# An attention recommender on one core: the order of work in the first and last loop bodies

## What was changed

The loads of Wq and Wk get a semaphore of their own, and their transposes wait for it alone; the transposes of `fw_rows` and `wv_sb` and ScalarE's copies of them stand behind the three weight products. The fill products stand in step 3 of body 0, behind the turning of the gathered rows. In body 0, step 2, the first values product and its copy stand ahead of the keys products. In the two last bodies VectorE makes the low part directly behind the centre, and the parts of the very last step (NI + 1, 3) are prepared in step 1, not 2. The first and second DNN layers are put into bodies NI and NI + 1 and use `keys_ps`; the third stands ahead of the final sums.

```diff
--- before.py
+++ after.py
@@ -162,6 +162,7 @@
         scores_ps = pb("scores_ps", [P, 512])
 
         loaded = sem("loaded")
+        qk_loaded = sem("qk_loaded")
         tail_loaded = sem("tail_loaded")
         x_loaded = sem("x_loaded")
         cst_loaded = sem("cst_loaded")
@@ -282,14 +283,22 @@
 
             return [] if k % L or isinstance(i, int) and i >= NI else [NSET // 2 * (k // L) + s for s in range(2)]
 
+        def prepared(i, k):
+
+
+            last = (NI + 1, L)
+            if (i, k) == (NI + 1, 1):
+                return last
+            return (NI + 1, 1) if (i, k) == (NI + 1, 2) else next_step(i, k)
+
         block = ctx.enter_context(nc.Block())
 
         @block.sync
         def _(sp):
             sp.dma_start(x_int[:], x_rows).then_inc(x_loaded, 16)
             sp.dma_start(cst[:], consts).then_inc(cst_loaded, 16)
-            sp.dma_start(wq_sb[:], Wq.rearrange("l e n -> e l n")).then_inc(loaded, 16)
-            sp.dma_start(wk_sb[:], Wk.rearrange("l e n -> e l n")).then_inc(loaded, 16)
+            sp.dma_start(wq_sb[:], Wq.rearrange("l e n -> e l n")).then_inc(qk_loaded, 16)
+            sp.dma_start(wk_sb[:], Wk.rearrange("l e n -> e l n")).then_inc(qk_loaded, 16)
             sp.dma_start(fw_rows[:], fw_v).then_inc(loaded, 16)
             sp.dma_start(wv_sb[:], Wv.rearrange("l e n -> e l n")).then_inc(loaded, 16)
             sp.dma_start(w1_sb[:], w1_v).then_inc(loaded, 16)
@@ -334,7 +343,7 @@
             sp.dma_start(out.rearrange("(c n) o -> c (n o)", n=CH), y[0:P:Q, :]).then_inc(stored, 16)
             sp.wait_ge(stored, 16)
 
-        N_LOADED = 16 * 6
+        N_LOADED = 16 * 4
         N_TAIL_LOADED = 16 * 4 * (P // HID)
 
         @block.gpsimd
@@ -539,21 +548,45 @@
                     mark_products(i, k)
                 if turns(i, k):
                     turn_rows(i, k)
+                if late and k == L:
+
+
+                    for _ in range(PAGE_FILL // 4):
+                        nc.tensor.matmul(fw_ps[0:Q, 2 * P:2 * P + 1], ident[:, 0:Q], ident[:, 0:1], start=True,
+                                         stop=True)
+                    for _ in range(PAGE_FILL % 4):
+                        pe.sem_inc(aligned, 1)
                 if k == NP - 1 and there(i, k):
                     dnn_product(i)
                 if k % L == 2 and there(i3, k3) and not late:
                     out_product(i3, k3)
+                if isinstance(i, int) and (i, k) == (NI, 2):
+
+                    pe.wait_ge(dnn_copied, 2 * NI)
+                    for n in range(B // CH):
+                        last = nc.tensor.matmul(keys_ps[n * Q:(n + 1) * Q, 1, 0, :], fold,
+                                                h1_part[:, n * CH:(n + 1) * CH], start=True, stop=True)
+                    last.then_inc(tail_pe, 1)
+                if isinstance(i, int) and (i, k) == (NI, 3):
+                    pe.wait_ge(h1_done, 1)
+                if isinstance(i, int) and (i, k) == (NI + 1, 0):
+                    pe.wait_ge(tail_loaded, N_TAIL_LOADED)
+                    nc.tensor.matmul(keys_ps[:, 1, 1, :], w2_blocks[:], h1[:], start=True, stop=True).then_inc(tail_pe, 1)
+                if late and k < L and there(i, k):
+                    values_product(i, k, 0)
                 if there(i, k) and not first:
                     pe.wait_ge(low_done[lay], count(i, k))
                     keys_product(i, k, 0)
                 if there(i, k):
                     if lay != LASTL and not late:
                         values_product(i, k, 0)
+                    if isinstance(i, int) and (i, k) == (NI + 1, 0):
+                        pe.wait_ge(h2_done, 1)
                     keys_product(i, k, 1)
                     if late and there(i3, k3):
                         out_ready(i3, k3)
                         out_product(i3, k3)
-                    if late and lay != LASTL:
+                    if late and k > L:
                         values_product(i, k, 0)
                     if lay != LASTL:
                         values_product(i, k, 1)
@@ -563,18 +596,10 @@
                 pe.wait_ge(x_float, c + 1)
                 nc.tensor.transpose(x_ps[c][:, 0:P], x_f[:, c, :], ident).then_inc(x_turned, 1)
 
-            pe.wait_ge(loaded, N_LOADED)
+            pe.wait_ge(qk_loaded, 16 * 2)
             for lay in range(L):
                 nc.tensor.transpose(w_ps[lay][:, 0:P], wq_sb[:, lay, :], ident)
                 nc.tensor.transpose(w_ps[lay][:, P:2 * P], wk_sb[:, lay, :], ident).then_inc(w_turned, 1)
-
-
-            for _ in range(PAGE_FILL // 4):
-                nc.tensor.matmul(fw_ps[0:Q, 2 * P:2 * P + 1], ident[:, 0:Q], ident[:, 0:1], start=True, stop=True)
-            for _ in range(PAGE_FILL % 4):
-                pe.sem_inc(aligned, 1)
-            nc.tensor.transpose(fw_ps[:, 0:F], fw_rows[:, :], ident[0:F, 0:F])
-            nc.tensor.transpose(fw_ps[:, P:2 * P], wv_sb[:, L - 1, :], ident).then_inc(fw_turned, 1)
 
             def make_m(lay):
                 pe.wait_ge(w_copied, lay + 1)
@@ -591,6 +616,9 @@
             pe.wait_ge(ids_ready, NG // P)
             make_m(1)
             make_m(2)
+            pe.wait_ge(loaded, N_LOADED)
+            nc.tensor.transpose(fw_ps[:, 0:F], fw_rows[:, :], ident[0:F, 0:F])
+            nc.tensor.transpose(fw_ps[:, P:2 * P], wv_sb[:, L - 1, :], ident).then_inc(fw_turned, 1)
             pe.wait_ge(fw_copied, 1)
             for h in range(H):
                 d = slice(h * DH, (h + 1) * DH)
@@ -614,18 +642,10 @@
             for i in range(NI, NI + LASTL):
                 for k in range(NP):
                     step(i, k)
-                    if i == NI + LASTL - 1 and k == 3:
-
-                        pe.wait_ge(residual_copied, 2 * NI)
-                        pe.wait_ge(dnn_copied, 2 * NI)
-                        for n in range(B // CH):
-                            last = nc.tensor.matmul(out_ps[n * Q:(n + 1) * Q, 0, :], fold,
-                                                    h1_part[:, n * CH:(n + 1) * CH], start=True, stop=True)
-                        last.then_inc(tail_pe, 1)
-            pe.wait_ge(tail_loaded, N_TAIL_LOADED)
-            pe.wait_ge(h1_done, 1)
-            pe.wait_ge(marks_copied, 2 * NI)
-            nc.tensor.matmul(out_ps[:, 1, :], w2_blocks[:], h1[:], start=True, stop=True).then_inc(tail_pe, 1)
+            pe.wait_ge(h2_done, 1)
+            pe.wait_ge(w3_done, 1)
+            pe.wait_ge(residual_copied, 2 * NI)
+            nc.tensor.matmul(out_ps[:, 0, :], w3_blocks[:], h2[:], start=True, stop=True).then_inc(tail_pe, 1)
             pe.wait_ge(quad_part_done, 1)
             pe.wait_ge(keys_copied[LASTL], 2 * NI)
             logit_ps = keys_ps[:, 0, 0, :].rearrange("p (n j q) -> p n j q", j=JT, q=QB)
@@ -635,9 +655,6 @@
                     n = min(per, B // PS - 2 - c * per)
                     nc.tensor.matmul(logit_ps[c * Q:(c + 1) * Q, 0:n, :, q], quad_sel[:, q, :],
                                      quad_part[:, c * per:c * per + n, :], start=True, stop=True)
-            pe.wait_ge(w3_done, 1)
-            pe.wait_ge(h2_done, 1)
-            nc.tensor.matmul(out_ps[:, 0, :], w3_blocks[:], h2[:], start=True, stop=True).then_inc(tail_pe, 1)
             pe.wait_ge(mark_part_done, 2 * NI)
             for q in range(QB):
                 for h in range(H + 1):
@@ -734,6 +751,7 @@
                     copy_values(i1, k1, 1)
                 if lay == LASTL and there(i, k):
                     copy_residual(i, k)
+                i2, k2 = prepared(i, k)
                 if there(i2, k2):
                     high_part(i2, k2)
                 if k == NP - 1 and there(i, k):
@@ -752,27 +770,36 @@
                     exponentials(i1, k1)
                 if lay == LASTL and there(i, k):
                     copy_marks(i, k)
+                if isinstance(i, int) and (i, k) == (NI, 2):
+                    act.wait_ge(tail_pe, 1)
+                    act.wait_ge(tail_loaded, N_TAIL_LOADED)
+                    nc.scalar.activation(h1[:], keys_ps[:, 1, 0, :], ACT.Relu, bias=b1_sb[:]).then_inc(h1_done, 1)
+                if isinstance(i, int) and (i, k) == (NI + 1, 0):
+                    act.wait_ge(tail_pe, 2)
+                    nc.scalar.activation(h2[:], keys_ps[:, 1, 1, :], ACT.Relu, bias=b2_sb[:]).then_inc(h2_done, 1)
                 for n, s in enumerate(turns(i, k)):
                     copy_rows(i, s, n)
+                if late and k < L and there(i, k):
+                    copy_values(i, k, 0)
                 if there(i, k) and not first:
                     copy_keys(i, k, 0)
                 if k % L == 2 and there(i, k) and not late:
                     copy_values(i, k, 0)
                 if there(i, k):
                     copy_keys(i, k, 1)
-                if late and lay != LASTL and there(i, k):
+                if late and k > L and there(i, k):
                     copy_values(i, k, 0)
 
             for lay in range(L):
```

(22 more changed lines are left out.)

## What the kernel has to compute

```python
e = emb_table[ids]                       # (2048, 24, 128)
att = e
for l in range(3):                       # 2 heads of 64
    Q, K, V = att @ Wq[l], att @ Wk[l], att @ Wv[l]      # split in heads
    scores = jnp.einsum('bhfd,bhgd->bhfg', Q, K)
    probs = jax.nn.softmax(scores, axis=-1)
    att = jnp.einsum('bhfg,bghd->bfhd', probs, V).reshape(B, F, E) + att
att_out = att.reshape(B, F * E) @ final_w
h = relu(e.reshape(B, F * E) @ W1 + b1)
h = relu(h @ W2 + b2)
return sigmoid(att_out + sigmoid(h @ W3 + b3))
```

## Baseline

| | |
|---|---|
| median of 3 runs | 1193.29 us |
| profiled execution: own time / span | 1194.98 / 1193.2 us |
| TensorE matmul busy | 1148.6 us (96%) |
| VectorE, ScalarE, GpSimd busy | 76%, 75%, 36% |
| mean granted clock of the core | 0.988 |
| first weight transpose on TensorE (L568), behind the load of `b_sb` | 9.80 us |
| last instruction of the chain (`y`, L801) starts | 1190.36 us |

### One profiled run, no edit

The page is one execution under the profiler, slowest core; times in us unless marked ns, Lnnn a source line. Parts: engine busy times, 40 slices in busy tenths (PEclk is TensorE's granted clock), DMA queues, the critical chain, the costliest instruction groups (busy, mean ns, idle before and its releaser), DMA issues.

```text
span 1193.2 us, 64917 instructions
## 1 busy us (share of the span) xinstructions
PE 1148.6 (96%) x28469; PEld 1042.0 (87%) x28469; DVE 904.2 (76%) x1693; ACT 890.4 (75%) x1459; POOL 424.6 (36%) x424
## 2 busy tenths in 40 slices
PE   5789999999999999999999999999999999999985
PEld 4688899999999999999999999999999999999974
DVE  2367777787887778788777888877788887778864
ACT  2567777877877787787778778878877887887753
POOL 6433424433433443343334334334433433442000
PEclk9899999999999999999999999999999999999988
DMA  3122212212221221222122122212212221221110
GB/s 81 48 52 51 59 45 53 59 46 53 57 55 46 53 59 44 54 58 55 46 53 58 45 53 59 53 48 53 57 46 53 59 53 48 53 57 44 29 27 10
DMA packets 42687, 60.67 MB, mean 51 GB/s; under 512 B 18432, under 2 KB 20120, under 8 KB 42652
## 3 DMA queue, kind: packets, MB, share of 16 engines
q1 hardware_dynamic: 30364, 34.96, 11.6%
q0 software_dynamic: 12288, 25.19, 8.3%
HBM read 26.53 MB, written 0.01 MB: 22 GB/s over the span
## 4 chain that ended last, share of the span: by engine, by line
PE 94%; DVE 2%; issue 1%; DMA 1%; SPq 1%; ACT 1%; ACTq 0%
PE keys_ps L472 36%; PE values_ps L497 20%; PE scores_ps L422 13%; PE out_ps L399 12%; PE out_ps L512 4%; PE values_ps L452 3%; PE out_ps L440 2%; PE values_ps L464 2%; SPq L320 1%; DMA blocks<-probsT 1%; DMA b_sb<-in_L_rec_b_dram 0%; DVE low L839 0%; PE keys_ps L573 0%; DVE probsT L858 0%; DVE input L823 0%
## 5 line engine op out<-in xcount | busy, mean ns | idle before, releaser
L352 POOL DMA_INDIRECT rows<-in_L_rec_emb_table_dram,ids_now x384 | 416.2, 1084 | 609.9 <-PE out_ps L512 510.1
L697 ACT COPY keys<-keys_ps 128x768 f32<-128x768 f32 x384 | 304.6, 803 | 102.0 <-PE keys_ps L472 82.5
L497 PE MATMUL values_ps<-wv_sb,input 128*128 128x128 f32 x2048 | 278.3, 279 | 2.3 <-ACT values L669 2.2
L497 PEld LDWEIGHTS values_ps<-wv_sb,input 128*128 128x128 f32 x2048 | 261.1, 192 | 8.0 <-ACT values L669 3.4
L472 PE MATMUL keys_ps<-high,mT_high 128*128 128x384 f32 x768 | 230.0, 381 | 12.1 <-DVE low L839 12.1
L472 PE MATMUL keys_ps<-high,mT_low 128*128 128x384 f32 x768 | 199.8, 342 | 0.0
L472 PE MATMUL keys_ps<-low,mT_high 128*128 128x384 f32 x768 | 199.2, 342 | 0.0
L714 ACT ACTIVATE probs<-centred 128x384 f32<-128x384 f32 x192 | 101.1, 527 | 119.4 <-DVE centred L814 119.4
L422 PEld LDWEIGHTS scores_ps<-keys,input 128*32 128x32 f32 x12288 | 157.2, 110 | 37.2 <-issue 17.9
L809 DVE TENSOR_REDUCE row_max<-scores_ps 128x16 f32<-128x384 f32 x192 | 106.7, 556 | 101.7 <-PE scores_ps L422 98.9
L839 DVE TENSOR_TENSOR low<-input,high 128x768 fp32r<-128x768 f32 x192 | 180.0, 938 | 3.4 <-ACT high L660 3.4
(11 more groups left out here) (90 smaller groups left out, 870.4 us busy)
## 6 DMA issues: line engine op xcount, KB each, us to landing
blocks<-probsT SPq DMA_DIRECT2D x512, 64.0 KB
rows<-in_L_rec_emb_table_dram,ids_now POOLq DMA_INDIRECT x384
w_sb<-in_L_rec_W_dram SPq DMA_DIRECT2D x1, 384.0 KB
x_int<-in_r_x_dram SPq DMA_DIRECT2D x1, 192.0 KB, 2.6
wq_sb<-in_L_rec_Wq_dram SPq DMA_DIRECT2D x1, 192.0 KB
wk_sb<-in_L_rec_Wk_dram SPq DMA_DIRECT2D x1, 192.0 KB
wv_sb<-in_L_rec_Wv_dram SPq DMA_DIRECT2D x1, 192.0 KB
cst<-consts_dram SPq DMA_DIRECT2D x1, 145.5 KB, 2.9
```

What stands on the lines that cost most here:

```text
L352: nc.gpsimd.indirect_dma_start(out=rows[:, s * GPS + k, :], out_offset=None, in_=emb_table, in_offset=bass.IndirectOffsetOnAxis(ap=ids_now ...
L497: last = nc.tensor.matmul(values_ps[:, (jt % TV) * E:(jt % TV + 1) * E], inputs[lay][:, p, jt * QB:(jt + 1) * QB, :].rearrange("p b f -> p ...
L697: copied = nc.scalar.copy(keys[:, h, :, :].rearrange("p b f -> p (b f)").rearrange("p (c n) -> p c n", c=2), keys_ps[:, h, :, 0:HALF])
```

## Timing with the edit

Run time went down by 1.3%.

The changed kernel took 1176.72 us in the median of 4 runs (1174.35 to 1177.88), the kernel before 1192.44 us in 4 runs beside them (1188.46 to 1193.64). The ratio, formed from the means, is 0.9871, 95% interval 0.9842 to 0.9901, so 1.3% faster. Its profiled execution took 1177.88 us, with a span (the part of an execution that the profile covers) of 1176.1 us; the span fell by 17.1 us.

What follows compares the result with a forecast made beforehand. TensorE was taken as the limit in the middle of the run, which stays unchanged; gains come where it waits or runs set-up work. Start 7.8 and end 4.0 us less: 1193.3 - 7.8 - 4.0 = 1181.5 us, range 1177 to 1186.

Steps and rivals of the forecast that it cites:

- Start, the turn: At the start, the first turn of gathered rows could start near 15.3 us instead of 21.38, so 6.1 us go.
- Start, the values product: At the start, values products of 1.72 us move into the first low part's wait; their copy's wait, about 0.6, goes too.
- Start, the fill in the gap: After the second turn, the 4.68 us fill does not quite fit TensorE's 4.15 us idle time, so 0.6 us comes back.
- The clock: At the start, denser work could raise the low granted clock sooner, worth perhaps 1 to 3 us more.
- End: In the last 45 us, the moved last low part and the DNN layers' removal from the end give 4.0 us less.
- the two earlier low parts: At the end, they gain nearly nothing, since block transfers end the same waits; one may cost 0.3 us.
- The last low part: At the end, made directly behind the centre, it pulls the last keys products ahead by 2.8 us.
- The DNN layers' new place: At the end, no DNN product stands before the last mark products, which then wait for VectorE's last sum: about 1.5 us less.
- The rival, that the loop's code moves: In 29 loop bodies, code one place further costs 0.5 us each, 14.5 us added, about 1196 us; slower: chance 0.03.

## Review

### Why the prediction was right, and where its terms were off

The forecast was 1181.5 us, 11.8 less than 1193.3, in a range of 1177 to 1186. The kernel took 1176.72 us, 15.7 us less than the runs of before beside it, whose median was 1192.44. That is 0.3 us below the range as it stands; the measured ratio 0.9871 applied to the 1193.29 us from which the forecast started gives 1177.9, at the low edge. The direction and the two places were right. The gain at the start was larger than forecast by about 3 us; at the end it was as forecast within what the traces can tell.

Times below are from one trace of each kernel. "The first copy" is ScalarE's copy of the first DNN product, "the last stretch" runs from its copy of the last one to the end. The fill is 86 small products without use, which only set where the loop's code lies.

**The main cause.** The first turn of gathered rows waited for the weights' set-up, although the rows it needs had long arrived. The turn's end moved from 22.89 to 15.47 us, where it waits for the gather. Two things stood in the set-up and either alone holds the turn back: with the fill products put back there the turn ended at 19.92 us, and with the first weight transposes again waiting for all loads, so that they started at 9.80 us and not at 5.62, it ended at 19.20. Together with the first values product, moved into a wait of 2.4 us, this brings the first copy from 40.94 to 30.05 us, 10.9 of the 17.1 us by which the trace got shorter. Between that and the start of the last stretch the gain grows to 12.5 us, without any gain in the loop (34.81 us per body against 34.82). That growth of 1.6 us has no cause that was found, and may be luck: three kernels with the same start differ by 2.8 us at the fifth copy. The last stretch gives 4.6 more, nearly all of it by the last low part, VectorE's remainder of the input for the last keys products, which no longer waits behind the mark sums.

**Start, the turn: 6.1 us forecast, 7.4 measured.** The step that the turn would start when the gather's sixth piece has landed was right. The landing was put at 15.3 us by adding 1.9 to an issue that ended at 13.41. It came near 14.5: the constants, which the first transposes wait for, landed 0.5 us earlier in that run (3.70 against 4.22), and the landing took 1.6. Another 0.6 us came from a step that the forecast lacked: half of the turn's products needed only the first pieces, ran from 13.52 on, and left 0.9 us of the turn's 1.5 behind the landing.

**Start, the values product: 2.3 us forecast, 3.1 measured.** With it put back behind the keys products the scores started 3.1 us later and the kernel took 1179.79 us. It shows a product of 1.80 us, a wait of 0.68 for its copy, and 0.6 of slower keys products.

**Start, the fill in the gap: 0.6 us of cost forecast, none measured.** The forecast's term was the fill's duration less the gap that it moved into, 4.68 less 4.15 us (0.5 by these numbers). The mis-sized part is the duration: 4.68 us was read in the set-up, where products ran slow. Six transposes of rows, for one, took 1.51 us at 21.38 in the kernel before, and the next six 0.88 us at 33.82. In the gap the same 86 fill products took 2.88 us, and 1.34 us of idle time was left; without any fill the DNN product started no earlier (29.07 us against 28.42). The Trainium skill, "TensorE: Matmul & The Clock Gate", Part 1, section "What's actually happening", says that the clock has two states and that activity releases the throttle. The durations agree with two speeds; the clock record does not show them there, as the last section says.

These terms, 1.3 us in the turn, 0.7 to the scores and 0.6 in the gap, make up 2.6 of the 3.1 us by which the first copy came earlier than forecast. The other 0.5 lies between the start of the DNN product and its copy (2.10 us before, 1.63 after), and its cause stays open.

**The clock: 1 to 3 us more, by denser work that raises the clock sooner, was named as possible, left out of the sum, and came, but not by the reason given.** The keys products behind the DNN product took 2.94 us and not 4.14, and the first keys products 3.57 and not 4.21. That denser work is the cause was not borne out: the slow stretch from the DNN product on was 5.6, 3.5 and 3.5 us in the three kernels that had no fill in the gap before it, and with the fill there 2.9, 3.4 and three times about 5.6 us. So the 1.2 us behind the DNN product are luck as far as these traces tell. In the changed kernel the granted clock was 0.50 (1.2 GHz) from 28 to 31 us, behind an idle time of 1.34 us, and 1.00 (2.4 GHz) from 32 on. The Trainium skill says of the cold stretch, in the same section, that "it's run-variable"; the traces agree, with 2.9 to 5.6 us for the same code.

**End: 4.0 us forecast, 4.6 measured.** Five kernels with the changed end had last stretches of 60.85 to 61.82 us, so the 0.6 is within their scatter. That the two earlier low parts gain nothing, since block transfers (the probabilities written into blocks by DMA) end the same waits, is in the changed kernel's timeline:

```profile
1141.79 1.15 PE L408 MATMUL out_ps<-blocks,values 64*64 64x48 f32 x64 [2.49 <-DMA blocks<-probsT]
...
1157.43 1.77 PE L408 MATMUL out_ps<-blocks,values 64*64 64x48 f32 x64 [3.71 <-DMA blocks<-probsT]
```

TensorE had finished the keys products earlier both times and then idled 2.49 and 3.71 us for the transfer. From the copy of the last DNN product to the second of these products pass 42.2 us, as many as before the change. The last low part was sized at 2.8 and brought 3.6, since a wait of 0.85 us instead of 3.46 also kept the last twelve keys products at full speed (2.35 against 3.8 us); with the low parts alone put back the last stretch was 64.77 us against 60.85.

The DNN layers' new place was sized at 1.5. Behind the last scores it did bring 1.5 us with the low parts put back, and 1.0 in the changed kernel, where the last mark products ran at half speed (the granted clock fell from 1.00 to 0.50 as they ran) behind an idle time of 2.03 us:

```profile
1171.16 1.35 PE L661 MATMUL keys_ps<-mark_part,cst 128*32 128x16 f32 x24 [2.03 <-DVE mark_part L896]
```

Behind the same idle time, with the low parts put back, they ran at full speed (granted clock 1.00):

```profile
1177.09 0.93 PE L656 MATMUL keys_ps<-mark_part,cst 128*32 128x16 f32 x24 [2.03 <-DVE mark_part L891]
```

But the forecast priced only what leaves the end, and put at nothing what the layers cost where they go. With the low parts as before, the last stretch was 64.77 us with the layers in their new place and 65.05 in the old: 0.3 us gained in all, less than the scatter.

**The rival, that the loop's code moves.** The prediction put 0.03 on a slower kernel: one more wait instruction stands before the loop, and if the code's fetch then cost 0.5 us per body, the kernel would take about 1196 us. That one place cost nothing (34.81 us per body against 34.82), nor did a second one (34.84). But a larger move costs far more than was priced: without the fill, the code 174 instructions earlier, a loop body took 41.10 us and the kernel 1355.68, and the added idle time is put down to no other engine and no transfer. That it is TensorE waiting for its own instructions is inferred. The change keeps the number of fill instructions ahead of the loop, so the loop keeps its place but for that one instruction. The Trainium skill, "Advanced Engine Details and Errata", section "ISA Cache", gives TensorE 128 KB of instruction cache in lines of 16 KB or 256 instructions. By division that would be 8 lines, though the same section also says "Only 2 cache lines!". With 8, an estimate of the loop's fit can be made: the trace's 28,469 products and as many weight loads over 32 groups are about 1,780 a body, nearly 7 lines. With the waits, which were not counted, a body may be just over 7 lines, and then it touches 8 or 9 depending on where it begins. The 6.3 us per body agree with that in kind; no run here shows the cache itself.

### What to carry to other kernels

Where work waits for two chains, a set-up and a transfer, find when each would end by itself. Here two things lengthened the set-up: the turn ended at 22.89 us with both, at 19.92 and 19.20 with one of them, and at 15.47 with neither, where the transfer sets the limit. Taking out one gains only its own share, and the gain stops at the other chain. Before moving or removing products that do nothing, ask what their count does to the place of the loop's code: here they cost nothing in a gap, and leaving them out costs 6.3 us per body. A duration read behind a wait may belong to the slow clock (4.75 us for products that took 2.88 elsewhere), so size a moved piece of TensorE work at both speeds, and count that a shortened wait can also speed up the work behind it. Work that leaves the end must be priced where it goes as well: 1.5 us gained at the very end were 0.3 over the whole last stretch.

### What the runs showed that was not expected

The place of the loop's code was worth 15% of the time (1355.68 against 1176.72 us), with waits of up to 3.1 us, put down to no other engine or transfer, in the middle of otherwise unchanged bodies.

The granted clock in the record and the speed of products did not always agree. Before the change, the record shows 1.00 for this stretch,

```profile
24.00:28.00 4.00, 2.68 (x8) 2.68 (x9) 0.96 (x1) 2.16 (x4) 3.09 (x4) 1.00 0.14 33
```

while pairs of keys products took 0.84 to 0.85 us in it, the time they take where the record shows 0.50, and 0.51 at full speed elsewhere. The prediction called the granted clock low in this part; the record has it at 1.00 from 8 to 38 us and at 0.50 only from 39 to 44. The Trainium skill, "TensorE: Matmul & The Clock Gate", section "Seeing it yourself", warns that these trace events were observed to be unreliable; here the durations were the better guide.
